# A layer of attention and experts on eight cores: one place per step, batch 1's x by itself, one output sum per batch

## The edit

The times and formulas go. Each engine gets a table with one place per step, and its list is the steps sorted by place; the tables of all engines are new, so the order differs in many spots. A ninth warm group is added. Batch 1's x is loaded by a DMA of its own, and x of batches 2 and 3 behind the last gate-and-up weights. The two "wo" products of a batch go to one bank with one sum. For the last batch the sums are turned round: first attention plus x into partial, and then y_bank plus partial into result. The tile hidden takes the place of the gate-and-up weights as loaded, with a wait for their split.

```diff
-NORM_AT = (-123.98, -56.28, -30.14, -14.9)
-PREP_AT = (-61.03, -28.69, -1.5, 19.08)
-GATE_AT = (-54.8, -17.89, 3.79, 46.8)
-SCAN_AT = (-11.65, 8.6, 33.52, 53.82)
-MAIN_AT = (5.79, 32.24, 54.55, 73.19)
-TAIL_AT = (13.62, 38.12, 69.48, 149.02)
-SCAN_STEP = (0.91, 0.87, 0.66, 1.24)
-MAIN_STEP = (1.06, 0.72, 0.96, 1.75)
...
-def steps_of_pe():
-
-    steps = []
-
-    def add(at, name, *index):
-        steps.append((at, len(steps), (name, *index)))
-
-    for b in range(B):
-        add(NORM_AT[b] + NORM_OFF[4], "xnT", b)
-        add(PREP_AT[b] + PREP_OFF[0], "rope", b, 0)
-        add(PREP_AT[b] + PREP_OFF[1], "rope", b, 1)
-        add(PREP_AT[b] + PREP_OFF[2], "vg", b)
...
+WARMS = 9
+DMA_GATES = tuple(b for b in range(B) if b not in PE_GATES)
+PADS = tuple(product(range(DEPTH), range(2)))
+PADS_ON_POOL = tuple(i for i in range(len(PADS)) if i not in PADS_ON_ACT)
+SPLITS_ON_POOL = tuple(i for i in range(WGU_PIECES) if i not in SPLITS_ON_DVE)
+PARTS_ON_POOL = tuple(b for b in range(B) if b not in PARTS_ON_DVE)
+SHIFT_ON_ACT = tuple(r for r in range(SHIFT_ROWS) if r not in SHIFT_ON_SP)
+MAIN_RUNS, VALUE_RUNS = H, 4
+
+
+def each(*counts):
+
+    return list(product(*(range(n) if isinstance(n, int) else n for n in counts)))
+
+
+def placed(counts, places):
+
+    steps = [(at, (name, *index)) for name in counts for at, index in zip(places[name], each(*counts[name]), strict=True)]
+    return [step for _, step in sorted(steps)]
+
+
+PE_COUNTS = {"xnT": (B,), "rope": (B, 2), "vg": (B,), "gates": (DMA_GATES,), "gates_b": (PE_GATES, GATE_FILLS),
+             "max": (B, HALVES), "pv": (B, VALUE_RUNS), "out": (B,), "outT": (B,), "wo": (B,), "main": (B,
+             MAIN_RUNS), "scan": (B, MAIN_RUNS), "warm": (WARMS,), "up": (NCH,), "down": (NCH,)}
+PE_PLACES = {
+    "xnT": (5, 15, 40, 55),
+    "rope": (8, 9, 19, 24, 63, 73, 95, 109),
+    "vg": (7, 18, 53, 113),
+    "gates": (46, 129, 200),
+    "gates_b": (23, 27, 31, 22, 30),
+    "max": (52, 71, 97, 121, 163, 171, 201, 234),
+    "pv": (88, 92, 112, 125, 142, 151, 162, 179, 191, 206, 226, 227, 240, 251, 263, 264),
+    "out": (147, 190, 242, 267),
+    "outT": (178, 197, 248, 271),
+    "wo": (189, 247, 259, 274),
+    "main": (64, 66, 70, 72, 76, 79, 81, 86, 90, 93, 96, 98, 101, 108, 110, 115, 119, 123, 126, 133, 136, 137,
+            141, 145, 149, 150, 153, 154, 160, 161, 167, 169, 174, 175, 181, 183, 185, 188, 192, 194, 202, 204,
+            208, 211, 215, 217, 220, 223, 225, 229, 231, 233, 236, 239, 241, 244, 245, 250, 252, 254, 256, 257,
+            260, 262),
+    "scan": (32, 33, 36, 39, 41, 43, 45, 47, 49, 50, 54, 56, 58, 60, 62, 65, 68, 74, 78, 80, 83, 84, 87, 89, 91,
+            94, 100, 104, 106, 111, 114, 117, 120, 124, 127, 130, 132, 134, 139, 140, 143, 144, 148, 152, 155,
+            158, 159, 165, 168, 173, 176, 180, 184, 186, 193, 195, 199, 205, 210, 212, 216, 221, 224, 230),
+    "warm": (0, 1, 2, 3, 4, 6, 12, 13, 17),
+    "up": (10, 11, 14, 16, 20, 21, 25, 26, 28, 29, 34, 44, 48, 61, 69, 75, 82, 99, 103, 107, 118, 122, 131,
+          135, 146, 166, 172, 182, 187, 203, 207, 214, 218, 232, 243, 246, 255, 261, 266, 268),
+    "down": (35, 37, 38, 42, 51, 57, 59, 67, 77, 85, 102, 105, 116, 128, 138, 156, 157, 164, 170, 177, 196, 198,
+            209, 213, 219, 222, 228, 235, 237, 238, 249, 253, 258, 265, 269, 270, 272, 273, 275, 276),
+}
...
+DVE_PLACES = {
+    "rope": (7, 8, 27, 35, 72, 80, 98, 109),
+    "max": (64, 78, 99, 119, 147, 150, 175, 191),
+    "out": (137, 166, 194, 206),
+    "wo": (164, 198, 203, 210),
+    "scan": (48, 49, 50, 53, 55, 56, 58, 59, 60, 62, 65, 66, 67, 68, 70, 73, 74, 82, 84, 85, 87, 89, 91, 92, 93,
+            96, 101, 106, 107, 113, 114, 116, 117, 120, 124, 126, 127, 128, 132, 133, 134, 135, 138, 140, 141,
+            142, 145, 148, 149, 151, 154, 158, 161, 162, 169, 170, 173, 176, 179, 181, 182, 185, 186, 187),
...
+PE_STEPS = placed(PE_COUNTS, PE_PLACES)
...
-        hidden = sb("hidden", [P, CHUNKS, S])
+        hidden = c("wgu").rearrange("p (n s) -> p n s", n=CHUNKS)
...
-        x_first_loaded, x_rest_loaded = sem("x_first_loaded"), sem("x_rest_loaded")
+        x_first_loaded, x_second_loaded, x_rest_loaded = sem("x_first_loaded"), sem("x_second_loaded"), sem("x_rest_loaded")
...
-            eng.wait_ge(x_rest_loaded if b else x_first_loaded, 16)
+            eng.wait_ge((x_first_loaded, x_second_loaded)[b] if b < 2 else x_rest_loaded, 16)
...
-                    b, t = index
+                    (b,) = index
                     pe.wait_ge(a_free, A_INDEX["outT", b] + 1)
                     if b == 0:
                         pe.wait_ge(wout_loaded, 16)
-                    mm(v_fill("wo", b, t)[:, 0:D], out_t[:, t * P:(t + 1) * P], wo,
-                       start=True, stop=True).then_inc(v_filled, 1)
+                    dst = v_fill("wo", b)
+                    for t in range(T):
+                        last = mm(dst[:, t * D:(t + 1) * D], out_t[:, t * P:(t + 1) * P], wo, start=True, stop=True)
+                    last.then_inc(v_filled, 1)
                 elif name == "up":
 
...
-                    if b > 1:
-                        dve.wait_ge(v_free, after_v("wo", b - 2, T))
-                    v.tensor_tensor(partial[:, b % 2, :, :],
-                                    y_bank[:, 0:T * D].rearrange("p (t d) -> p t d", t=T),
-                                    xin[:, b, :, :], ALU.add).then_inc(partial_done, 1)
+                    last_batch = b == B - 1
+                    if b > 1 and not last_batch:
+                        dve.wait_ge(v_free, V_INDEX["wo", b - 2] + 1)
+                    if last_batch:
+                        dve.wait_ge(v_free, V_INDEX["wo", b] + 1)
+                        dve.wait_ge(stored, 16 * b)
+                    y = y_bank[:, 0:T * D].rearrange("p (t d) -> p t d", t=T)
+                    v.tensor_tensor(result[:, :, :] if last_batch else partial[:, b % 2, :, :], y,
+                                    partial[:, b % 2, :, :] if last_batch else xin[:, b, :, :], ALU.add)\
+                        .then_inc(partial_done, 1)
...
-                    b, t = index
-                    src = filled("wo", b, t)
-                    dve.wait_ge(partial_done, b + 1)
-                    if b > 0:
-
-                        dve.wait_ge(stored, 16 * b)
-                    v.tensor_tensor(result[:, t, :], src[:, 0:D], partial[:, b % 2, t, :], ALU.add)\
-                        .then_inc(v_free, 1)
+                    (b,) = index
+                    src = filled("wo", b)[:, 0:T * D].rearrange("p (t d) -> p t d", t=T)
+                    if b == B - 1:
+                        dve.wait_ge(v_free, V_INDEX["wo", b - 2] + 1)
+                        v.tensor_tensor(partial[:, b % 2, :, :], src, xin[:, b, :, :], ALU.add).then_inc(v_free, 1)
+                    else:
+                        dve.wait_ge(partial_done, b + 1)
+                        if b > 0:
+
+                            dve.wait_ge(stored, 16 * b)
+                        v.tensor_tensor(result[:, :, :], src, partial[:, b % 2, :, :], ALU.add).then_inc(v_free, 1)
 
         @block.gpsimd
...
+                    elif ch % WGU_CHUNKS == 0:
+                        pool.wait_ge(wgu_split[ch // WGU_CHUNKS], 1)
...
-                    dma(xin[:, 1:B, :, :], tokens(x[1:B])).then_inc(x_rest_loaded, 16)
+                    dma(xin[:, 1:2, :, :], tokens(x[1:2])).then_inc(x_second_loaded, 16)
+            dma(xin[:, 2:B, :, :], tokens(x[2:B])).then_inc(x_rest_loaded, 16)
             at = COLS["wo"][0]
...
-                    sp.wait_ge(v_free, after_v("wo", b, T))
+                    if b == B - 1:
+                        sp.wait_ge(partial_done, B)
+                    else:
+                        sp.wait_ge(v_free, V_INDEX["wo", b] + 1)
```

More of the change, by code:

```diff
@@ L1 @@
 from contextlib import ExitStack
+from itertools import product
 import numpy as np
@@ L95 @@
 NCH = B * CHUNKS
-NORM_AT = (-123.98, -56.28, -30.14, -14.9)
-PREP_AT = (-61.03, -28.69, -1.5, 19.08)
-GATE_AT = (-54.8, -17.89, 3.79, 46.8)
-SCAN_AT = (-11.65, 8.6, 33.52, 53.82)
-MAIN_AT = (5.79, 32.24, 54.55, 73.19)
-TAIL_AT = (13.62, 38.12, 69.48, 149.02)
-SCAN_STEP = (0.91, 0.87, 0.66, 1.24)
-MAIN_STEP = (1.06, 0.72, 0.96, 1.75)
-UP_AT = (-50.97, -46.28, -34.33, -28.8, -27.83, -20.23, -18.21, -15.62, -13.99, -12.02, -9.21, -6.57, -2.93,
-         -0.72, 0.08, 9.55, 9.67, 13.46, 14.31, 22.81, 27.99, 32.78, 34.13, 38.6, 41.96, 42.99, 52.63, 54.93,
-         58.61, 62.52, 62.8, 66.49, 70.07, 75.83, 78.85, 80.2, 84.36, 86.65, 92.88, 93.63)
@@ L110 @@
[L110 to L131, removed]
@@ L132 @@
-TAIL_OFF = (16.54, 32.28, 59.26, 57.7, 95.51)
-def steps_of_pe():
-    steps = []
-    def add(at, name, *index):
-        steps.append((at, len(steps), (name, *index)))
-    for b in range(B):
-        add(NORM_AT[b] + NORM_OFF[4], "xnT", b)
-        add(PREP_AT[b] + PREP_OFF[0], "rope", b, 0)
-        add(PREP_AT[b] + PREP_OFF[1], "rope", b, 1)
```

(88 more changed lines are left out.)

## The program it belongs to

```python
x = L0_attn_x                       # (32, 256, 128)
xn = _layernorm(x, axis=-1)
# attention: 16 heads of 8; q, k with rotary terms
scores = jnp.einsum('bqhd,bkhd->bhqk', xq, xk) / np.sqrt(hd)
probs = jax.nn.softmax(scores.astype(jnp.float32), axis=-1)
out = jnp.einsum('bhqk,bkhd->bqhd', probs, xv).reshape(B, S, nh * hd)
attn = jnp.einsum('bso,ho->bsh', out, wo)
# experts: 16 of width 64, the best 2 weighted, and a shared one of width 256
g = jnp.einsum('td,ehd->teh', xt, We_gate)
u = jnp.einsum('td,ehd->teh', xt, We_up)
y_all = jnp.einsum('teh,edh->ted', jax.nn.silu(g) * u, We_down)
y = jnp.sum(take_along_axis(y_all, inds) * scores, axis=1)
shared = jax.nn.silu(xt @ Ws_gate.T) * (xt @ Ws_up.T) @ Ws_down.T
return x + attn + (y + jax.nn.sigmoid(xt @ Wsg.T) * shared)
```

## Baseline

| what | value |
|---|---|
| time, median of 3 runs | 141.93 us (140.23 to 141.94) |
| the profiled execution, its own time | 140.01 us |
| its span on the slowest core (core 6) | 138.2 us |
| spans and mean granted TensorE clock, cores 1, 4, 6 | 138.0, 137.3, 138.2 us at 0.988 |
| the same, cores 0, 2, 3, 5, 7 | 136.8, 136.1, 136.3, 136.4, 136.2 us at 0.998 to 1.000 |
| busy: PE, DVE, ACT, POOL | 126.4, 99.1, 79.9, 57.3 us |
| xin<-x for batches 1 to 3, 384 KB, issue to landing | 7.8 us |

### Its profile

How to read it: one execution, slowest core, us unless ns; L and a number is a source line. 1 busy time by engine, 2 the same in 40 slices (tenths; PEclk the granted TensorE clock), 3 DMA queues, 4 the chain that set the end, 5 groups by cost and what they waited for, 6 DMA issues and landing times.

```text
span 138.2 us, 3389 instructions; the slowest of 8 cores (136.1 to 138.2 us)
## 1 busy us (share of the span) xinstructions
PE 126.4 (91%) x1174; PEld 101.1 (73%) x1174; DVE 99.1 (72%) x281; ACT 79.9 (58%) x196; POOL 57.3 (41%) x73
## 2 busy tenths in 40 slices
PE   6899299999779759999999999999999999999992
PEld 4798279997447649777579867599678686977791
DVE  5437986868999928998668979889986756434132
ACT  7456865755451148675547867558667366675310
POOL 5274184997156016763009793043301000933200
PEclk9999959999999999999999999999999999999999
DMA  3999203710361095003625945400000096000111
GB/s 65 191 269 307 108 26 90 190 40 12 114 193 33 7 232 112 2 18 108 169 63 143 205 116 133 101 4 2 5 5 0 2 245 139 2 2 5 38 38 38
DMA packets 7217, 12.34 MB, mean 89 GB/s; under 512 B 1131, under 2 KB 5409, under 8 KB 6433
## 3 DMA queue, kind: packets, MB, share of 16 engines
q1 hardware_dynamic: 6864, 12.05, 34.1%
q10 hardware_dynamic: 337, 0.09, 0.4%
HBM read 9.91 MB, written 2.15 MB: 87 GB/s over the span
## 4 chain that ended last, share of the span: by engine, by line
PE 68%; DMA 8%; DVE 7%; issue 6%; POOL 4%; ACT 3%; SPq 1%; DVEq 0%; POOLq 0%
PE gu_bank L463 16%; PE y_bank L621 12%; PE pv_bank L567 11%; PE a_bank L532 10%; PE v_bank L542 8%; DMA const<-consts 5%; PE a_bank L521 3%; PE v_bank L463 3%; DMA rows<-shift 3%; POOL hidden L977 2%; ACT rows L688 1%; DVE neg_max L876 1%; PE v_bank L579 1%; POOL rows L946 1%; PE v_bank L594 1%
## 5 line engine op out<-in xcount | busy, mean ns | idle before, releaser
L735 ACT ACTIVATE probs<-a_bank 128x512 f32<-128x512 f32 x64 | 36.8, 598 | 18.5 <-PE a_bank L532 17.7
L876 DVE TENSOR_REDUCE neg_max<-v_bank 128x2 f32<-128x512 f32 x64 | 42.7, 685 | 4.6 <-PE v_bank L542 3.9
L977 POOL TENSOR_TENSOR hidden<-hidden_u,gates_b 128x256 f32<-128x256 f32 x40 | 28.4, 736 | 33.3 <-DVE hidden_u L898 18.7
L542 PE MATMUL v_bank<-rows 123*128 123x256 bf16 x128 | 24.5, 275 | 1.9 <-DVE neg_max L876 1.4
L532 PE MATMUL a_bank<-rows 125*128 125x256 bf16 x128 | 24.3, 274 | 2.1 <-DMA rows<-shift 1.9
L463 PE MATMUL gu_bank<-xnT_high,weights_high 128*128 128x256 f32 x80 | 25.3, 316 | 0.7 <-DVE hidden_u L898 0.7
L890 DVE SCALAR_TENSOR_TENSOR act<-tanh,gu_bank 128x256 f32<-128x256 f32 x40 | 16.5, 414 | 11.0 <-ACT tanh L756 10.8
L756 ACT ACTIVATE tanh<-gu_bank 128x256 f32<-128x256 f32 x40 | 15.3, 383 | 15.2 <-PE gu_bank L463 14.4
L621 PE MATMUL y_bank<-const,hidden 128*128 128x128 f32 x160 | 23.2, 276 | 0.0
L463 PE MATMUL gu_bank<-xnT_low,weights_high 128*128 128x256 f32 x80 | 22.6, 282 | 0.0
L463 PE MATMUL gu_bank<-xnT_high,weights_low 128*128 128x256 f32 x80 | 22.5, 281 | 0.0
(11 more groups left out here) (86 smaller groups left out, 163.1 us busy)
## 6 DMA issues: line engine op xcount, KB each, us to landing
gates_b<-gates_dram SPq DMA_DIRECT2D x6, 576.0 KB, 7.2
const<-consts SPq DMA_DIRECT2D x6, 256.0 KB, 8.7
parts_dram<-parts SPq DMA_DIRECT2D x4, 384.0 KB, 3.5
rows<-parts_dram SPq DMA_DIRECT2D x8, 192.0 KB
rows<-parts_dram SPq DMA_DIRECT2D x4, 256.0 KB
const<-consts SPq DMA_DIRECT2D x1, 704.0 KB, 11.0
rows<-parts_dram SPq DMA_DIRECT2D x4, 128.0 KB
out<-result SPq DMA_DIRECT2D x4, 128.0 KB, 1.7
```

The costliest lines, as they stand in the source:

```text
L542: last = mm(dst[:, t * S:(t + 1) * S], qrows[b % DEPTH][0:SCAN_ROWS, s, t * P:(t + 1) * P], krows[b % DEPTH][0:SCAN_ROWS, s, :], start=Tru ...
L735: act_fn(probs[:, s % PB, :, :], src[:, :].rearrange("p (t s) -> p t s", t=T), ACT.Exp, scale=SCALE).then_inc(a_free, 1)
L876: v.tensor_reduce(neg_max[:, half, at, :], src[:, :].rearrange("p (t k) -> p t k", t=T), AX_X, ALU.max, negate=True).then_inc(v_free, 1)
L977: g.tensor_tensor(hidden[:, ch, :], hidden_u[:, n % HU, :], gates_b[b % DEPTH][:, min(ch, PAIRS), :], ALU.mult).then_inc(hidden_done, 1)
```

## Expected

The prediction took TensorE to set the time. Its terms for clock, waits and tail came to 4.4 us, of which about two thirds, 2.9 us, was taken, giving 139.0 us, range 136.0 to 141.8 us.

## Measured

Faster: a run takes 6.3% less time than it did.

The changed kernel takes 132.13 us (median of 4 runs, 131.74 to 132.71) where the kernel before takes 141.94 us in the same session. The ratio is 0.937, 95% interval 0.925 to 0.949: about 9.0 us less. The medians of the kernel before hold some executions in which one die ran slower; the ratios leave those out, so a ratio and two medians can differ a little. In the profiled executions the slowest core's span falls from 138.2 to 130.0 us, by 8.2 us, and no core shows a granted clock under 0.999 where cores 1, 4 and 6 had 0.988.

The account below looks back on a forecast made before the run.

Parts of the forecast that it names:

- the early terms: First 52 us: clock 1.7 us, wait for batch 1's normalised x 1.0, wait for the shift DMA 1.0, smaller waits 0.5.
- TensorE has work in nearly every record from 60 to 130 us: TensorE sets the time there, 9.85 of 10 us busy at 80 to 90 us; open time lies in the first 52 us.
- About two thirds of the early gain stays: Whole kernel: of 4.4 us counted, 2.9 us stays, since time saved early may come back as waits for VectorE.
- The strongest counter-case: VectorE, 60 to 110 us: queued scans and hidden steps add 4 us, ending at 145 us; slower by over 2% given 0.08.
- Smaller waits: Waits other than those for batch 1's normalised x and the shift DMA: about 0.5 us to be won.
- The shift wait: Between first max and first main step: about 5 us of work instead of 3.5 cuts the 1.9 us wait by 1.0.
- The clock: TensorE, first 52 us: granted clock of 0.72 loses about 1.7 of six us; 1.7 us counted as won.
- The wait for batch 1's normalised x: TensorE, first 52 us: stands 1.8 us; separate x load, warm groups and an up step ahead win 1.0 us.
- The tail: Kernel end: one 0.42 us add replaces an add and 0.49 us pair, TensorE's 0.61 us product moves earlier; net 0.2 us.

## Looking back

### Why the prediction was wrong

It said 139.0 us, 2.9 us less than before, with 136.0 to 141.8 as the range. The kernel takes 132.13 us, about 9.0 us less. **The main cause of the gain is the new order of steps, and it works over the whole run, where the prediction looked for it only in the first 52 us and at the tail.** With the new order (and batch 1's x loaded by itself) only up to batch 0's first main step and the old order behind it, the ratio to the kernel before was 0.968 (span 133.6 us against 138.2); carried on to batch 1's first main step, 0.956 (131.9 us); throughout, with the new sums, 0.937 (130.0 us). With the old order up to batch 0's first main step and the new order and sums behind it, the part behind that step took 86.9 us instead of 88.7. Batch 1's x loaded alone, without the new order, gave a ratio of 1.000.

Two steps failed. The first: hardly anything was to be won behind the first 52 us; 1.8 to 3.6 us were. The second: the early terms came to 4.2 us, of which 2.8 were to stay; 4.6 us came with the early part alone, and 5.9 us separate the whole new order from the one that keeps the old early part (135.9 against 130.0 us).

- **TensorE has work in nearly every record from 60 to 130 us, so only the first 52 us and the end were summed.** This step failed. TensorE's busy time was full there (67.50 of 68 us from 52 to 120 us), but its matmuls came at 667 in that stretch, and 683 with the new order; with the new order only ahead of it, 667 again. The prediction had 0.2 us for all that lies behind, the tail. The new order and sums behind the first main step win 1.8 us of span when the order ahead is the old one (88.7 to 86.9 us), and 3.6 us when it is the new one (133.6 to 130.0).
- **About two thirds of the early gain stays, as VectorE will hand some back.** The new early order alone starts batch 0's main steps 5.65 us earlier (43.85 against 49.50 us) and ends 4.6 us earlier. So something is handed back behind it, 1.0 us, but four fifths stay even with the old order behind. The strongest counter-case, 4 us lost in waits for VectorE at 60 to 110 us, did not come (its 145 us should have been 145.9 by its own terms).
- **Smaller waits, 0.5 us.** This term was far too small. The small rows of the list of waits add up to 3.6 us in the kernel before and to 1.8 us in the changed one, where the wait for hidden_u, up from 0.7 to 1.2 us, is the most of it. All named waits together, but for the one at the very start, fell from 7.7 to 1.8 us, by 5.9 us; the prediction had counted 2.5 for them.
- **The shift wait, 1.0 us.** The wait was 1.9 us and went whole, and not by the reason given alone, more work between the first max step and the first main step. That work grew from 3.7 to 4.8 us, but the second shift transfer also landed 1.8 us after its issue instead of 4.1. With the max step moved back to thirteen scans, only 2.7 us stood between the two, the transfer took 1.8 us, TensorE's weight load waited 0.2 us, and the kernel took 132.13 us, the same. Why the transfer is shorter in the new order is open; with batch 1's x alone in the old order it took 3.3 us.
- **The clock, 1.7 us.** The mechanism was right and the size somewhat high for the slowest core. Without two of the warm groups the granted clock from 16 to 22 us fell back to 0.72 and the kernel took 133.05 us (span 131.3 against 130.0): 0.9 to 1.3 us.
- **The wait for batch 1's normalised x, 1.0 us.** The wait of 1.8 us went, and TensorE's next one, for batch 0's hidden_u, grew from 0.7 to 1.2 us: 1.3 us net. The single load matters, but through another engine: with x of three batches together in the new order, VectorE stood 3.08 us for it ahead of a weight split, TensorE 1.5 us for the split, and the kernel took 133.42 us.
- **The tail, 0.2 us.** By the two timelines 0.60 us became 0.45 us. It was not tested by itself.

What stays open is which moves within the new order win the rest. Of the 4.6 us that the early part alone brings, 0.9 to 1.3 us is the clock, and the position of one step, the first max, is worth nothing; no run takes the remainder apart. Nor was the order behind the first main step split further than at batch 1's, and the new sums and the place of hidden were not taken out by themselves.

### What to carry to other kernels

Where an engine looks full, count what it gets through: instructions per microsecond, and the weight loads' busy time, showed 16 matmuls more in a stretch in which matmul busy time said 67.50 and 67.97 of 68 us. See which kinds they are before turning a count into time. Add up all rows of the list of waits, and check the sum against the open time of the windows: the small rows came to 3.6 us where 0.5 had been counted.

In a kernel whose engines each run a fixed list in order, the parts of an order depend on each other. The early part alone brought 4.6 us and the later part alone 1.8, both together 8.2. A load that is worth nothing alone (ratio 1.000) cost 1.3 us when taken from the new order. And joining the new order to the old one with five GpSimd steps and a chain of VectorE's gating steps a little too early took the ratio from 0.968 to 1.005, a fall of the clock on seven of eight cores included. When an order is bisected, check each queue at the joint for a step that waits for a DMA ahead of work others need.

### What had not been expected of the hardware

A stand of TensorE of about 2 us was followed by a fall of its clock, and not on all cores alike: without the two warm groups TensorE stood 2.3 us on core 0, and five of eight cores showed a mean clock of 0.987, three 0.999 or more, in one execution of one program. The length of the stand does not sort them: one of the three that kept their clock stood longest, 2.87 us (core 1). In the kernel before, stands of 1.81 and 0.70 us came ahead of the fall on core 6, and three cores fell; in the changed kernel, with 1.21 us left on core 3, none did. The Trainium skill, page "TensorE: Matmul & The Clock Gate", section "What's actually happening", says that the clock is throttled by default, to 1.2 from 2.4 GHz, and that activity releases it. The rows at 0.72, a mean over six microseconds, fit a change between those two levels within the stretch.
